# Toeplitz products of two banks interleaved over all four 64x64 tiles of TensorE

### What does this kernel compute?

```python
h = _layernorm(x) * (1 + ca) + sa
    # inside the block:
    K = mix @ exp(-(tau * dt)[:, None] * t[None, :])        # one kernel per channel
    y = irfft(rfft(u, 2 * T) * rfft(K, 2 * T))[..., :T] + D[None, :, None] * u
    x = x + y
    g = gelu(_layernorm(x) @ fc1_w.T + fc1_b) @ fc2_w.T + fc2_b
x = x + ga * block(h)
h = _layernorm(x) * (1 + cb) + sb
x = x + gb * tanh(h @ w0 @ w1 @ w2 + bias)
```

### What was edited?

Each second bank (3, 5, ... 31) is computed with its halves exchanged: the product of the upper token half goes to the lower half of the PSUM bank, and the other way round. The banks from 2 on are issued in pairs, channel by channel, so that four products in a row use the four combinations of upper and lower partitions in and out. VectorE adds an exchanged bank in two operations of 64 partitions. Bank 2 moves behind the last `y_of`, and a pair waits for the PSUM bank of its second member.

```diff
+        def swapped(n):
+            return n % 2 and n > 1
...
-                    v.tensor_tensor(hc, hc, bank, ALU.add).then_inc(conv_added, 1)
+                    for half, at in ((top, bot), (bot, top)) if swapped(n) else ((slice(0, P), slice(0, P)),):
+                        last = v.tensor_tensor(hc[half, :, :], hc[half, :, :], bank[at, :, :], ALU.add)
+                    last.then_inc(conv_added, 1)
...
-            def convolve(n):
-                if n >= len(CONV_RING):
-                    pe.wait_ge(conv_added, n + 1 - len(CONV_RING))
-                for c in range(n * BANK_CHANS, (n + 1) * BANK_CHANS):
-                    ring, place = c // SLOT_CHANS % SLOTS, c % SLOT_CHANS
-                    if place == 0:
-                        pe.wait_ge(toep_in[ring], 32 * (c // SLOT_CHANS // SLOTS + 1))
-                    col = c % BANK_CHANS * TILES
-                    for half in (top, bot):
-                        last = mm(conv_bank(n)[half, col:col + TILES], toep[half, ring, place, :],
-                                  zh[half, :, :, c].rearrange("p g b -> p (g b)"), True, True)
-                last.then_inc(conv_mm, 1)
+            def channel(n, c):
+                ring, place = c // SLOT_CHANS % SLOTS, c % SLOT_CHANS
+                if place == 0:
+                    pe.wait_ge(toep_in[ring], 32 * (c // SLOT_CHANS // SLOTS + 1))
+                col = c % BANK_CHANS * TILES
+                for half, to in ((top, bot), (bot, top)) if swapped(n) else ((top, top), (bot, bot)):
+                    last = mm(conv_bank(n)[to, col:col + TILES], toep[half, ring, place, :],
+                              zh[half, :, :, c].rearrange("p g b -> p (g b)"), True, True)
+                return last
+
+            def convolve(*banks):
+                if banks[-1] >= len(CONV_RING):
+                    pe.wait_ge(conv_added, banks[-1] + 1 - len(CONV_RING))
+                for i in range(BANK_CHANS):
+                    for n in banks:
+                        last = channel(n, n * BANK_CHANS + i)
+                        if i == BANK_CHANS - 1:
+                            last.then_inc(conv_mm, 1)
 
             convolve(0)
             y_of(G - 2, (G - 2) % 2)
...
             convolve(1)
-            convolve(2)
             y_of(G - 1, (G - 1) % 2)
-            for n in range(3, CONV_BANKS):
+            for n in range(2, CONV_BANKS, 2):
                 if n == 4:
                     pe.wait_ge(y_added, G)
-                convolve(n)
-                if weight_bank_at(n) is not None:
-                    transpose_weights(weight_bank_at(n))
+                convolve(n, n + 1)
+                if weight_bank_at(n + 1) is not None:
+                    transpose_weights(weight_bank_at(n + 1))
```

### Where does the old version spend its time?

The page is one execution under the profiler, slowest core; times in us unless marked ns, Lnnn a source line. Parts: engine busy times, 40 slices in busy tenths (PEclk is TensorE's granted clock), DMA queues, the critical chain, the costliest instruction groups (busy, mean ns, idle before and its releaser), DMA issues.

```text
span 666.3 us, 11787 instructions
## 1 busy us (share of the span) xinstructions
PE 602.3 (90%) x4377; PEld 535.8 (80%) x4377; DVE 510.2 (77%) x762; ACT 335.7 (50%) x629; POOL 305.2 (46%) x186
## 2 busy tenths in 40 slices
PE   5568787699995999999999999999999999999974
PEld 2546555588994889899898998999989989899873
DVE  5889999954435688887878878788887787886864
ACT  3469998701103434745537446464364543745433
POOL 5679899617675131432334324333253233441332
PEclk9579899998996999999999999999999999999996
DMA  6899202419633000202202022020120210202201
GB/s 202 241 239 246 4 1 59 101 40 207 171 95 126 1 1 1 64 1 64 63 0 63 0 63 63 0 63 28 35 63 0 63 46 17 63 0 64 64 1 63
DMA packets 57640, 44.75 MB, mean 67 GB/s; under 512 B 24453, under 2 KB 55306, under 8 KB 57610
## 3 DMA queue, kind: packets, MB, share of 16 engines
q1 hardware_dynamic: 57298, 44.33, 24.4%
q10 hardware_dynamic: 312, 0.01, 0.0%
HBM read 31.73 MB, written 12.60 MB: 67 GB/s over the span
## 4 chain that ended last, share of the span: by engine, by line
PE 75%; DVE 8%; POOL 8%; issue 4%; ACT 2%; DMA 1%; SPq 0%; POOLq 0%; ACTq 0%; DVEq 0%
PE ps L1105 43%; PE ps L1290 28%; POOL z L524 4%; POOL h L540 3%; PE ps L1278 2%; PE ps L1267 2%; DVE ps L784 1%; DMA w_raw<-in_L_attn_fc_w_dram 1%; DVE spl L891 1%; DVE ym L829 1%; POOL rstd L534 1%; ACT z L615 1%; PE ps L1209 1%; ACT fT L707 0%; DVE hid_lo L980 0%
## 5 line engine op out<-in xcount | busy, mean ns | idle before, releaser
L702 ACT ACTIVATE gel<-ps,fc1b_c 128x512 f32<-128x512 f32 x128 | 87.4, 684 | 199.5 <-PE ps L1105 187.1
L1290 PE MATMUL ps<-fc_hi,hid_lo 128*128 128x256 f32 x512 | 145.2, 284 | 0.0
L1290 PE MATMUL ps<-fc_lo,hid_hi 128*128 128x256 f32 x512 | 144.6, 282 | 0.0
L1290 PE MATMUL ps<-fc_hi,hid_hi 128*128 128x256 f32 x512 | 144.1, 282 | 0.1
L1105 PE MATMUL ps<-g_hi,fc_hi 128*128 128x512 f32 x256 | 106.4, 416 | 2.5 <-DVE g_lo L980 2.5
L568 POOL TENSOR_TENSOR xr<-s,xr 128x1024 f32<-128x1024 f32 (+1 forms) x17 | 38.7, 2277 | 149.5 <-DVE s L1038 149.5
L1004 DVE CAST hid_hi<-gel 128x512 fp32r<-128x512 f32 x128 | 54.6, 426 | 67.7 <-ACT gel L702 67.7
L1105 PE MATMUL ps<-g_lo,fc_hi 128*128 128x512 f32 x256 | 106.4, 415 | 0.0
L1105 PE MATMUL ps<-g_hi,fc_lo 128*128 128x512 f32 x256 | 106.3, 415 | 0.0
L980 DVE TENSOR_TENSOR hid_lo<-gel,hid_hi 128x512 fp32r<-128x512 f32 x128 | 99.5, 777 | 4.4
L1290 PEld LDWEIGHTS ps<-fc_lo,hid_hi 128*128 128x128 f32 x512 | 96.3, 188 | 3.4
(11 more groups left out here) (147 smaller groups left out, 1217.9 us busy)
## 6 DMA issues: line engine op xcount, KB each, us to landing
h<-in_L_attn_x_dram SPq DMA_DIRECT2D x16, 512.0 KB, 5.1
toep<-toep_d SPq DMA_DIRECT2D x32, 256.0 KB, 4.7
xr<-in_L_attn_x_dram SPq DMA_DIRECT2D x16, 512.0 KB, 4.6
out_dram<-tb SPq DMA_DIRECT2D x15, 512.0 KB, 3.2
toep_d<-kpad SPq DMA_DIRECT2D x2, 2048.0 KB, 12.9
w_raw<-in_L_attn_fc_w_dram SPq DMA_DIRECT2D x8, 256.0 KB, 4.6
wm<-in_L_wmod_dram SPq DMA_DIRECT2D x1, 1024.0 KB, 11.7
wm<-in_L_wmod_dram SPq DMA_DIRECT2D x2, 256.0 KB, 3.6
```

Of the source, the lines that this page charges most:

```text
L702: act.activation(gel[:, m % 2, :], f1[:, m % 2, :], ACT.Gelu, bias=fc1b_c[:, m:m + 1]).then_inc(gelu_done, 1)
L1290: last = pe.matmul(by_batch(acc)[:, b, :], g[:, ring, b * P:(b + 1) * P], w[:, m, :], start=m == 0 and n == 0 and b % 2 == 0, stop=m == MB ...
```

### What were the times without the change?

| what | us |
|---|---|
| median of three runs | 667.52 (667.08 to 668.74) |
| the profiled execution, own time | 668.01 |
| its span in the trace | 666.3 |
| TensorE matmuls busy | 602.3 |
| VectorE busy | 510.2 |
| ScalarE busy | 335.7 |
| GpSimd busy | 305.2 |
| Toeplitz matmuls, 1024 records, from 135.5 to 203.3 | 58.9 busy |

### What did the forecast say?

The prediction took TensorE to set the Toeplitz stage's pace, unchanged at 1.78 us a bank. About 1.5 us more at the end against about 1 us saved gave +0.5 us: 668.0 us, range 655 to 671.

### What happened to the run time?

Faster: a run takes 1.6% less time than it did.

| what | before | after |
|---|---|---|
| median, us | 668.13 (667.08 to 669.47, 4 runs) | 657.54 (656.03 to 660.12, 4 runs) |
| ratio, 95% interval | | 0.9844 (0.9803 to 0.9885) |
| profiled execution, own time / span, us | 668.01 / 666.3 | 658.71 / 657.0 |
| Toeplitz matmuls busy, us | 58.9 | 33.2 |
| first Toeplitz matmul to first statistics behind the stage, us | 135.47 to 204.28: 68.8 | 135.32 to 194.13: 58.8 |

The change made the kernel faster by 1.6%, about 10.6 us. TensorE's Toeplitz work shrank by 25.7 us, the stage by 10.0 us.

What follows compares the result with a forecast made beforehand.

Steps and rivals of the forecast that it cites:

- The step that failed: Toeplitz matmuls: with starts in order, the next product overlaps only a product's second record, whichever tile; pace unchanged.
- two weight loads in flight: Toeplitz stage, 30 ns of timeline: five matmuls but no more than two weight loads, so two tiles already overlap.
- The small terms: Around the Toeplitz stage: what remains with the pace unchanged, a longer end against an earlier carried product, sum +0.5 us.
- the last carried product: Toeplitz stage: goes one bank earlier, weight loads start up to 1.8 us sooner, transfer wait falls about 1 us.
- a longer end: Stage end: banks 30 and 31 finish together, leaving more adds before the statistics, about 1.5 us more.
- The extra adds: VectorE in the Toeplitz stage: fifteen adds of about 0.69 us, 10.3 us, less than its 19.9 us idle.
- The other side: Toeplitz stage: exchanged tiles run beside others; GpSimd's 1.34 us a bank and transfers set pace; near 656 us; faster 0.37.

### Why the forecast of no change was wrong

**The main cause.** The forecast was 668.0 us, no change; measured were 657.54 us. The change doubles the number of 64x64 tiles at work. An fp32 product shows as two matmul records, and a tile started one record of 64 columns about every 0.11 us, with two tiles as with four; so 57 ns a record became 28 to 31, and the Toeplitz matmuls fell from 58.9 to 33.2 us. The exchange of halves is what does it: with pairs and alternating banks but no exchange the kernel took 667.93 us, a ratio to before of 0.9993 (0.9973 to 1.0012), and a pair of banks (64 records) took 3.74 us against 2.00.

**The step that failed.** The forecast said that each fp32 product is two records on one tile, that the second has to wait for its weights, and that "if matmuls start in order, the next product can overlap only with that second record, whichever tile it uses". The condition does not hold. With two products in a row on the same tile, where starts in order would have left at most two tiles at work, a pair still took 2.00 us. With the two banks of a pair computed one behind the other, the next bank's products started beside the last ones of the bank before, and the kernel took 660.65 us. In these runs TensorE takes products of a free tile ahead of those that wait for a busy one.

The Trainium skill (TensorE: Matmul & The Clock Gate, Part 3, The mechanism) says that matmuls start and end strictly in the order of the program. The 2.00 us a pair with the same tile twice in a row are hard to square with that for these fp32 products; here the measurement decides. The Trainium skill (TensorEngine Tiling (Array Packing), Key Properties) says that different tiles can load weights and multiply in parallel, and the records of the kernel after, which start in groups of four within some 20 ns, agree.

**What the trace of before did show.** The forecast read two weight loads in flight as two overlapping tiles, and put the pace of 56 ns a record down to the order of the products. The trace of before already spoke against that order. It has the Toeplitz records in eleven unbroken stretches, and in each the records start in twos from the first group on, about every 0.11 us behind it. One stretch begins so (us):

```
160.804 160.811 | 160.981 160.988 | 161.091 161.098
```

With starts in order and the second record of each product held up by its own weights, the first record of a stretch would start alone. What the trace could not tell, with two tiles in use, is whether the 0.11 us belong to a tile, in which case more tiles are more pace, or to the whole engine.

**The small terms.** The forecast took 1 us off for the last carried product, which is issued one bank earlier, added 1.5 us for a longer end, and came to +0.5 us. With the pairs and the earlier product but no exchange the kernel was 0.07% faster than before, which is no difference, and the stage (first Toeplitz matmul to first statistics behind) took 69.0 us against 68.8. There the last Toeplitz matmul came 1.1 us sooner after the first and the statistics 1.4 us later after the last, so both sizes were near; but that kernel has no half-adds, and 0.9 us of its end is a wait for GpSimd, so the reason given for the 1.5 us is not shown. In the kernel after the end was mis-sized: from the last Toeplitz matmul's start to the statistics it took 5.4 us against 1.0 before, 4.4 more, since GpSimd's adds, which the forecast left out there, ended last.

**The extra adds.** VectorE adds an exchanged bank in two operations, and the second was to be free, since VectorE idled. It was nearly free, for another reason: VectorE's idle time for TensorE fell to 3.7 us, but with one add per exchanged bank the kernel took 657.24 us, as the transfers and GpSimd still held the stage at 57.8 us.

**The other side.** The forecast's counter-case named the outcome: exchanged tiles run beside the others, GpSimd's 1.34 us a bank and the transfers then set the pace, 656 us. Faster was given the chance of 0.37. The counter-case had the mechanism and came within 1.6 us, but that closeness is in part luck: its 12 us were worked out from GpSimd's pace over 30 banks, and GpSimd added without a break over the last 11 only. With the transfers lightened the gain was about 19 us. The range of 655 to 671 held the time through this case.

**Where the rest of the gain went.** The matmuls saved 25.7 us, the stage 10.0, so 15.7 were taken back inside the stage. With the refills of the Toeplitz ring cut to a quarter the stage lost 9.5 us more (49.3 against 58.8 us) and the kernel took 648.88 us: that much was the transfers, which in the kernel before already moved 235 GB/s with all DMA engines busy from 150 to 160 us. With the banks of a pair one behind the other the Toeplitz matmuls had taken 50.2 us and the stage 60.2, in one run: the further 17 us off the matmuls shortened the stage by 1.4. With the second VectorE operation and most of GpSimd's adds cut as well it lost another 6.2 us (43.1 us). 9.5 + 6.2 = 15.7. The split holds for this order of cuts, and the 6.2 us, from one run, are not divided between the two engines. The Trainium skill (TensorEngine Tiling (Array Packing), PSUM Bottleneck) warns that tiling speeds up TensorE but not the emptying of PSUM. The last step bears on that only in part, since VectorE's adds read PSUM and GpSimd's adds behind them do not, and transfers came first here.

### What carries over to other kernels?

When small matmuls start in groups with a fixed cadence, ask whether the cadence belongs to a tile or to the whole engine; a trace that uses only some of the tiles cannot say, and a short trial that opens the others can. The order in which products were issued mattered less here than that all tiles had work close ahead: two in a row on one tile cost nothing, 16 in a row on two tiles (a whole bank) let four tiles overlap only around the end of each bank. Before counting a gain on the engine that sets the pace, add up what follows close behind: here the transfers, with the DMA engines full, and the adds of VectorE and GpSimd left 10 of 25.7 us.

### What did the runs show of the hardware?

- A 64x64 tile took 0.11 us for one fp32 record of 64 columns, alone among two or among four. Products of 128x128 with 256 columns of fp32 started a record every 216 ns just ahead of the stage in the kernel before (132.142, 132.358, 132.574 us), 0.84 ns a column, so 64 columns would stream in an estimated 54 ns; what fills the other half of a tile's 0.11 us was not tried.
- VectorE's add of 64 partitions and 512 columns took 687 ns, that of 128 partitions 685 ns: half the partitions saved nothing.
- Behind the stage, the first 24 large matmuls of the MLP took 8.65 us after and 7.15 before, at a granted clock, a mix of the levels of 1.2 and 2.4 GHz, of 0.58 from 200 to 210 us and 0.73 from 210 to 220 us. Between the Toeplitz matmuls and the transposes ahead of these, TensorE had idled 8.7 us after and 4.5 before. That the shorter stage costs these 1.5 us is not shown: without the exchange, with a stage as long as before and 5.6 us idle, they took 8.09 us, and with a quarter of each refill, after 9.2 us idle, 7.25.
